# Reciprocals through DRAM in one write and four reads, with head columns ordered by half, and a new order of the work on four engines

## The diff under test

The four writes of the reciprocals, one for each tile of 128 tokens, become one write of all 128 partitions (`z_all` has 32 rows for it instead of 16). The columns of the denominators' mask are ordered so that the heads of the lower 64 partitions of z come first, then those of the upper 64; so one read fills both halves of two chunks, and four reads take the place of eight. The semaphore counts follow. Beside that the calls in the programs of TensorE, ScalarE, VectorE and GpSimd are put in another order, in the first batch, in the body and in the last batches; no call is added or taken out. The denominators of a batch move from the end of its body to the start of the next.

```diff
@@ -49,7 +49,8 @@
     denmask = np.zeros((P, NC, DW))
     for j in range(NC):
         for s in range(2):
-            denmask[D * s:D * s + D, j, head_of(j, s)] = 1.0
+            h = head_of(j, s)
+            denmask[D * s:D * s + D, j, NC * (h % 2) + h // 2] = 1.0
     last = np.zeros((1, H * KVW))
     last[0] = np.tile([0.0] * D + [1.0] * (KVW - D), H)
     out = np.zeros((P + 1, H * KVW))
...
@@ -115,7 +116,7 @@
 
         den, recip = sb("den", [P, P]), sb("recip", [P, P])
         z = sb("z", [P, NC, T])
-        z_all = nc.dram_tensor("z_all", (H, T), F32).ap()
+        z_all = nc.dram_tensor("z_all", (DW, T), F32).ap()
         calm = sb("calm", [P, T], F32R)
         tail = sb("tail", [P, 8, T])
 
...
@@ -238,14 +239,12 @@
 
 
                 need(sp, recip_ready, b, 1, 1)
-                for t in range(NT):
-                    sp.dma_start(z_all[:, P * t:P * t + P], recip[DW * t:DW * t + H, :]).then_inc(z_out, 16)
-                need(sp, z_out, b, 16 * NT, 16 * NT)
+                sp.dma_start(z_all.rearrange("h (t n) -> t h n", t=NT), recip[:, :]).then_inc(z_out, 16)
+                need(sp, z_out, b, 16, 16)
                 for i in range(QUADS):
-                    for s in range(2):
-                        sp.dma_start(z[D * s:D * s + D, 2 * i:2 * i + 2, :],
-                                     z_all.rearrange("(c s) n -> s c n", s=2)[s:s + 1, 2 * i:2 * i + 2, :]
-                                     .to_broadcast([D, 2, T])).then_inc(z_in[i], 16)
+                    sp.dma_start(z[:, 2 * i:2 * i + 2, :].rearrange("p c n -> p (c n)"),
+                                 z_all[0:H, :].rearrange("(s a c) n -> s a (c n)", s=2, a=1)[:, :, 2 * T * i:2 * T * (i + 1)]
+                                 .to_broadcast([2, D, 2 * T])).then_inc(z_in[i], 16)
 
             def body(b, par, two):
                 load_x(b + 1)
...
@@ -546,41 +545,41 @@
...
                 ktv(0, 0)
                 ktv(0, 1)
                 project_g(0, 0, 0)
                 project_g(0, 0, 1)
-                project_g(0, 0, 2)
-                denominators(0)
 
             def body(b, par, two):
+                denominators(b - 1)
+                project_g(b - 1, 1 - par, 2)
+                transpose_x(b)
                 project_g(b - 1, 1 - par, 3)
                 project_g(b - 1, 1 - par, 4)
                 project_g(b - 1, 1 - par, 5)
-                transpose_x(b)
                 project_g(b - 1, 1 - par, 6)
                 project_g(b - 1, 1 - par, 7)
                 numerators(b - 1, 0, ybank[2:4])
...
@@ -616,33 +615,33 @@
                 project_q(b, par, 4)
                 if two:
                     tail_r(b - 2)
+                project_q(b, par, 5)
                 ktv(b, 0)
                 ktv(b, 1)
                 project_out(b - 1, 2)
                 project_out(b - 1, 3)
                 if two:
                     tail_v(b - 2)
-                project_q(b, par, 5)
+                project_out(b - 1, 4)
                 project_q(b, par, 6)
-                project_out(b - 1, 4)
+                project_q(b, par, 7)
                 project_out(b - 1, 5)
-                project_q(b, par, 7)
-                project_g(b, par, 0)
                 project_out(b - 1, 6)
                 project_out(b - 1, 7)
+                project_g(b, par, 0)
                 project_g(b, par, 1)
-                project_g(b, par, 2)
                 tail_attn(b - 1)
-                denominators(b)
 
             def final():
+                denominators(B - 2)
+                project_g(B - 2, 0, 2)
                 project_g(B - 2, 0, 3)
                 project_g(B - 2, 0, 4)
                 transpose_x(B - 1)
                 project_g(B - 2, 0, 5)
+                numerators(B - 2, 0, ybank[2:4])
                 project_g(B - 2, 0, 6)
                 project_g(B - 2, 0, 7)
-                numerators(B - 2, 0, ybank[2:4])
                 project_k(B - 1, 1, 0)
                 project_k(B - 1, 1, 1)
                 numerators(B - 2, 1, (dbank, sbank), other=True)
...
@@ -691,21 +690,21 @@
                 project_g(B - 1, 1, 2)
                 project_g(B - 1, 1, 3)
                 project_g(B - 1, 1, 4)
+                numerators(B - 1, 0, ybank[2:4])
                 project_g(B - 1, 1, 5)
-                numerators(B - 1, 0, ybank[2:4])
+                project_g(B - 1, 1, 6)
                 numerators(B - 1, 1, abank)
-                project_g(B - 1, 1, 6)
                 project_g(B - 1, 1, 7)
                 tail_x2(B - 2)
                 numerators(B - 1, 2, ybank[2:4])
                 numerators(B - 1, 3, abank)
+                tail_k(B - 2)
                 project_out(B - 1, 0)
-                tail_k(B - 2)
                 project_out(B - 1, 1)
                 project_out(B - 1, 2)
+                project_out(B - 1, 3)
                 tail_r(B - 2)
                 tail_v(B - 2)
-                project_out(B - 1, 3)
                 project_out(B - 1, 4)
                 project_out(B - 1, 5)
                 project_out(B - 1, 6)
...
@@ -1081,32 +1081,32 @@
                 tanh_g(B - 1, 3)
                 tanh_g(B - 1, 4)
                 tanh_g(B - 1, 5)
-                tanh_g(B - 1, 6)
                 norm_x1(B - 2, 0)
                 round_o(B - 1, 0)
+                take_prev_k(B - 2)
+                take_prev_r(B - 2)
                 round_o(B - 1, 1)
-                take_prev_r(B - 2)
-                take_prev_k(B - 2)
                 round_o(B - 1, 2)
                 round_o(B - 1, 3)
+                round_o(B - 1, 4)
+                take_k(B - 2)
+                tanh_g(B - 1, 6)
                 tanh_g(B - 1, 7)
-                take_k(B - 2)
-                square_k(B - 2)
-                round_o(B - 1, 4)
                 round_o(B - 1, 5)
                 take_r(B - 2)
+                square_k(B - 2)
                 round_o(B - 1, 6)
                 round_o(B - 1, 7)
                 end_take_attn(0)
                 end_take_attn(1)
+                end_prev_r(0)
                 end_prev_k(0)
-                end_prev_r(0)
+                end_prev_k(1)
                 end_prev_r(1)
-                end_prev_k(1)
                 end_relu(0)
                 norm3(B - 2)
+                end_take_r(0)
                 end_relu(1)
-                end_take_r(0)
                 end_take_r(1)
                 end_store()
 
...
@@ -1238,7 +1238,7 @@
 
             def reciprocals(b):
                 need(dve, den_out, b, 1, 1)
-                need(dve, z_out, b, 16 * NT, 0)
+                need(dve, z_out, b, 16, 0)
                 dve.reciprocal(recip[:, :], den[:, :]).then_inc(recip_ready, 1)
 
             def gate_numerator(b, c, banks):
...
@@ -1249,7 +1249,7 @@
 
             def gate_z(b, c):
                 need(dve, gn_ready, b, NC, c + 1)
-                need(dve, z_in[c // 2], b, 32, 32)
+                need(dve, z_in[c // 2], b, 16, 16)
                 dve.tensor_tensor(o[:, c, :], th[:, c, :], z[:, c, :], ALU.mult).then_inc(o_ready, 1)
 
             def moments_attn(b):
...
@@ -1426,9 +1426,9 @@
                 reciprocals(0)
 
             def body(b, par, two):
-                rest_xt(b, par)
                 if two:
                     moments_x1(b - 2, par)
+                rest_xt(b, par)
                 gate_numerator(b - 1, 0, ybank[2:4])
                 gate_numerator(b - 1, 1, ybank[2:4])
                 elu_k(b, 0)
...
@@ -1449,29 +1449,28 @@
                 elu_k(b, 7)
                 gate_numerator(b - 1, 6, (dbank, sbank))
                 gate_numerator(b - 1, 7, (dbank, sbank))
+                gate_z(b - 1, 4)
                 elu_q(b, 0)
-                gate_z(b - 1, 4)
                 elu_q(b, 1)
+                moments_x(b + 1)
                 if two:
                     shift_k(b - 2)
                     shift_r(b - 2)
-                moments_x(b + 1)
+                gate_z(b - 1, 5)
                 elu_q(b, 2)
+                elu_q(b, 3)
                 take_ktx(b, 0)
                 take_ktx(b, 1)
-                elu_q(b, 3)
-                gate_z(b - 1, 5)
                 gate_z(b - 1, 6)
                 elu_q(b, 4)
+                elu_q(b, 5)
                 gate_z(b - 1, 7)
+                take_ksum(b, 0)
+                take_ksum(b, 1)
                 if two:
                     mix(b - 2)
-                take_ksum(b, 0)
-                take_ksum(b, 1)
-                elu_q(b, 5)
+                    moments_mix(b - 2)
                 elu_q(b, 6)
-                if two:
-                    moments_mix(b - 2)
                 elu_q(b, 7)
                 norm_x(b + 1)
                 moments_attn(b - 1)
...
@@ -1529,14 +1528,14 @@
                 moments_x1(B - 2, 0)
                 gate_numerator(B - 1, 0, ybank[2:4])
                 gate_numerator(B - 1, 1, ybank[2:4])
+                gate_z(B - 1, 0)
+                gate_z(B - 1, 1)
```

(159 more changed lines are left out.)

## What the kernel has to compute

```
x = x + LN(attn(LN(x)))
x = x + LN(ffn(LN(x)))

attn: q, k, v, g = x@Wq, x@Wk, x@Wv, x@Wg + bg      (16 heads of 64)
      q, k = elu(q) + 1, elu(k) + 1;  g = sigmoid(g)
      kv = sum_n k[n,d] v[n,e];  z = 1 / clip(q . sum_n k[n], 1e-6)
      out = ((q * 64**-0.5) @ kv) * z * g;  return out @ Wo
ffn:  xr, xk = mixes of x and x shifted by one token
      r = sigmoid(xr @ W_r);  k = relu(xk @ W_k)**2;  return r * (k @ W_v)
```

## The kernel as it stood

| | before |
|---|---|
| time, median of 3 (lowest to highest) | 364.44 us (362.78 to 366.93) |
| the profiled execution's own time | 360.85 us |
| its span | 359.0 us |
| TensorE matmul busy | 339.1 us, 94%, 2271 instructions |
| TensorE weight load busy | 243.0 us, 68% |
| VectorE busy | 287.4 us, 80% |
| ScalarE busy | 268.8 us, 75% |
| GpSimd busy | 241.8 us, 67% |
| 16 DMA engines, queue of SyncE | 26.03 MB, 30.1% |
| granted clock of TensorE, mean | 0.99 |

### Profiler output for the unedited kernel

How to read it: one execution, slowest core, us unless ns; L and a number is a source line. 1 busy time by engine, 2 the same in 40 slices (tenths; PEclk the granted TensorE clock), 3 DMA queues, 4 the chain that set the end, 5 groups by cost and what they waited for, 6 DMA issues and landing times. The chain is left out here.

```text
span 359.0 us, 7656 instructions
## 1 busy us (share of the span) xinstructions
PE 339.1 (94%) x2271; PEld 243.0 (68%) x2271; DVE 287.4 (80%) x691; ACT 268.8 (75%) x476; POOL 241.8 (67%) x252
## 2 busy tenths in 40 slices
PE   5999999999999999999999999999999989997753
PEld 4776667775888578875788477865788458754533
DVE  5877399769987899869887899779986898579665
ACT  6976786668976898679876898679868897658322
POOL 2481469926976678946976677856975479826833
PEclk9999999999999999999999999999999999999996
DMA  7500190009300580009200670019100750066001
GB/s 259 144 3 1 46 231 22 1 6 222 73 0 3 124 204 0 3 18 229 79 0 0 146 179 0 0 42 238 47 3 4 171 123 4 2 160 136 3 1 58
DMA packets 26752, 26.79 MB, mean 75 GB/s; under 512 B 3553, under 2 KB 18017, under 8 KB 26722
## 3 DMA queue, kind: packets, MB, share of 16 engines
q1 hardware_dynamic: 26048, 26.03, 30.1%
q10 hardware_dynamic: 674, 0.40, 0.4%
HBM read 24.06 MB, written 2.36 MB: 74 GB/s over the span
## 5 line engine op out<-in xcount | busy, mean ns | idle before, releaser
L1632 POOL TENSOR_TENSOR k_lo<-k,k_hi 128x512 fp32r<-128x512 f32 x64 | 88.0, 1399 | 28.1 <-ACT k_hi L801 27.9
L1638 POOL TENSOR_TENSOR o_lo<-gate_out,o_hi 128x512 fp32r<-128x512 f32 x64 | 86.3, 1377 | 13.0 <-ACT o_hi L834 13.0
L809 ACT ACTIVATE e<-bank,minus 128x512 f32<-128x512 f32 x64 | 43.5, 686 | 22.7 <-PE bank L280 21.8
L1253 DVE TENSOR_TENSOR gate_out<-gate_out,z 128x512 f32<-128x512 f32 x64 | 54.5, 888 | 0.5 <-DMA z<-z_all 0.2
L278 PE MATMUL bank<-xt_hi,whi 128*128 128x512 f32 x128 | 53.7, 419 | 0.0
L1215 DVE SCALAR_TENSOR_TENSOR q<-e,bank 128x512 f32<-128x512 f32 x64 | 43.5, 682 | 12.5 <-ACT e L809 11.7
L820 ACT ACTIVATE gate_out<-bank,bias 128x512 f32<-128x512 f32 x64 | 42.1, 689 | 13.9 <-PE bank L280 13.5
L280 PE MATMUL bank<-xt_hi,wlo 128*128 128x512 f32 x128 | 50.7, 396 | 0.0
L279 PE MATMUL bank<-xt_lo,whi 128*128 128x512 f32 x128 | 50.6, 396 | 0.0
L795 ACT ACTIVATE e<-bank,minus 128x512 f32<-128x512 f32 x64 | 42.3, 684 | 8.7 <-PE bank L280 8.5
L1209 DVE SCALAR_TENSOR_TENSOR k<-e,bank 128x512 f32<-128x512 f32 x64 | 42.6, 684 | 3.5 <-ACT e L795 3.0
(11 more groups left out here) (124 smaller groups left out, 688.4 us busy)
## 6 DMA issues: line engine op xcount, KB each, us to landing
z<-z_all SPq DMA_DIRECT2D x64, 256.0 KB, 5.4
x_res<-in_L_attn_x_dram SPq DMA_DIRECT2D x8, 256.0 KB, 7.1
x_in<-in_L_attn_x_dram SPq DMA_DIRECT2D x7, 256.0 KB, 6.9
out_dram<-y_out SPq DMA_DIRECT2D x6, 256.0 KB, 6.9
tail<-in_L_attn_Wk_dram SPq DMA_DIRECT2D x1, 512.0 KB, 4.8
tail<-in_L_attn_Wq_dram SPq DMA_DIRECT2D x1, 512.0 KB, 5.8
tail<-in_L_attn_Wg_dram SPq DMA_DIRECT2D x1, 512.0 KB, 6.6
tail<-in_L_attn_Wv_dram SPq DMA_DIRECT2D x1, 512.0 KB, 7.4
```

Of the source, the lines that this page charges most:

```text
L809: act.activation(e[:, c % RING, :], ybank[c % 2][:, :], ACT.Exp, bias=minus1[:, 0:1]).then_inc(eq_ready, 1)
L1253: dve.tensor_tensor(o[:, c, :], th[:, c, :], z[:, c, :], ALU.mult).then_inc(o_ready, 1)
L1632: pool.tensor_tensor(k_lo[:, i % RING, :], k[:, i % RING, :], k_hi[:, i % RING, :].bitcast(F32), ALU.subtract).then_inc(klo_ready, 1)
L1638: pool.tensor_tensor(o_lo[:, c % RING, :], o[:, c, :], o_hi[:, c % RING, :].bitcast(F32), ALU.subtract).then_inc(olo_ready, 1)
```

## Timing with the edit

The edit cost 62.2% of the run time.

| | before | after |
|---|---|---|
| time, median (lowest to highest) | 365.35 us of 4 (362.78 to 366.93) | 592.36 us of 4 (591.01 to 593.22) |
| ratio to before, 95% interval | | 1.622 (1.611 to 1.633) |
| span of the profiled execution | 359.0 us | 589.9 us |
| TensorE matmul busy | 339.1 us, 94% | 387.7 us, 66% |
| VectorE busy | 287.4 us, 80% | 282.5 us, 48% |

A forecast was written before the change was run, and what follows sets the result against it. The prediction took TensorE, and the hand-overs among the engines, to bound the kernel. From 364.4 us it took 2 us for the new order and 1 us in the last batch: 361.4 us, range 355.5 to 367 us.

The forecast's parts named there:

- Eight reads issued in 5.15 us become four of about 2.6 us: Path of the reciprocals: fewer reads, with fewer writes, should make the last chunks ready some 3.8 us sooner.
- One write of about 0.45 us for four of 1.71 us: Path of the reciprocals: four writes issued in 1.71 us were to become one of about 0.45 us.
- Off the path in seven batches: In seven batches with work beneath the transfers, their shorter path was not to count; VectorE's z products had waited 0.2 us.
- The new order gains 2 us in the body: Reordered calls were to remove a tenth of TensorE's 17.9 us of waits, 0.3 us a batch, 2 us in all.
- the whole forecast gain of 3 us: The two gains subtracted from 364.4 us: 2 us from the new order and 1 us in the last batch.
- The last batch gains 1 us: In the last batch, first two products ahead of two gate numerators, with z sooner, should start about 1 us earlier.
- a cap: ScalarE's normalization of the batch before, just ahead of its first rounding, was said to limit the last batch's 1 us.
- The way to be slower: Mix and moments on VectorE wait for the previous tail product, emptying TensorE's queue 0.6 us in seven batches: 368.6 us.
- four fifths: How busy VectorE, ScalarE and GpSimd were said to stay in the 45 us windows from 70 to 250 us.

## Review

### Why the prediction was wrong

The main cause of the outcome is the shape of the four reads that bring z, the broadcast reciprocals, back from DRAM. The outermost dimension of their source is the two halves of the heads, and each read then runs on 2 of the 16 DMA engines: while only reads are under way the engines' share is 0.13 and they move 52 GB/s. A read of 512 KB takes 10.2 us. VectorE waited 147.6 us for z and 57.7 us for x, which is queued behind it, and the kernel lost 227.0 us. With the reads alone split by half again, so that each leads with 64 partitions, the kernel took 365.72 us (ratio 1.003 to before). With these transfers and the old order of calls it took 585.04 us. With reads of the same number and size that lead with 4 and with 16 blocks it took 444.00 and 366.38 us.

Point by point:

- **"Eight reads issued in 5.15 us become four of about 2.6 us, so the last chunks are ready some 3.8 us sooner."** This is the step that failed. It took the time to issue the reads for the time until their data is there, and it took for granted that twice the bytes in one transfer move at the same rate. The leading size of the access pattern, which the change takes from 64 to 2, was not costed. The four reads took 12.3 to 19.8 us to issue and 10.2 us each to land. Where the reads do spread, over sixteen leading blocks, the four are issued in 2.46 us, as forecast, but the last chunk is hardly sooner. The reads of the last batch keep the DMA engines busy until about 328.6 us in the kernel before, 10.7 us after the first was issued, and until about 331.7 us with sixteen blocks, 10.1 us after. The engines are full in between, so the bytes set the end and not the issues (windows of both kernels, in the columns length, busy us of TensorE, weight load, VectorE, ScalarE and GpSimd, granted clock, DMA share, GB/s; the first two rows are the kernel before, the others the one with sixteen blocks; the share can read a little over 1 when all engines are busy):

```profile
320.00:328.00 8.00, 6.38 (x45) 2.63 (x44) 7.61 (x18) 5.90 (x12) 3.71 (x6) 1.00 1.05 230
328.00:329.00 1.00, 0.74 (x3) 0.27 (x2) 1.00 (x3) 1.00 (x3) 1.00 (x2) 1.00 0.58 121
...
324.00:330.00 6.00, 4.51 (x25) 2.17 (x21) 5.85 (x16) 2.94 (x7) 2.13 (x5) 1.00 1.04 229
331.00:332.00 1.00, 0.98 (x12) 0.10 (x4) 0.31 (x1) 1.00 (x2) 0.27 (x1) 1.00 0.68 152
```

- **One write of about 0.45 us for four of 1.71 us.** It took 0.60 us, and the first read followed it 2.54 us after its issue began (244.16 to 246.70), against 2.78 us before (315.14 to 317.92). That saves 0.24 us and not 1.3, since most of the time lies between the end of the issue and the first read, which waits for the write to land.
- **Off the path in seven batches.** That was true of the old transfers, for which VectorE waited 0.2 us in the whole run, and was wrongly carried over to the new ones. Slack is a number: in a steady batch before, the first product with z comes 6.7 us after the first read (206.33 - 199.65), and a chunk that takes 12.2 us (258.93 - 246.70) is beyond it.
- **The new order gains 2 us in the body.** Not seen. With the reads by half, and so with the order, the write and the head order of the change, the kernel is at 1.003 (0.997 to 1.010) of before, where the whole forecast gain of 3 us would be 0.992. Of the 17.9 us that TensorE's weight loads waited for k and for the gate between 70 and 295 us, 1.6 us went away (12.2 and 4.1 us against 13.7 and 4.2), about the tenth that was guessed. But the batches did not come closer: 40.11 us between the first reads of neighbouring steady batches (121.39 to 281.81 us) against 39.92 us (119.72 to 279.38 us), and 39.91 us against 38.54 us to the last one. Where the waits went was not isolated, and the profiled execution of the kernel before (360.85 us) was faster than each of its timed runs, so small differences between the two profiles are not safe.
- **The last batch gains 1 us.** With the reads by half, the first product starts 5.03 us after the first read of the last batch and not 5.88 us, nearly the 1 us forecast. It comes too early to be of use. The prediction had named a cap, ScalarE's normalization of the batch before, which runs just ahead of the first rounding. It starts 5.84 us after the first read, against 5.71 before, as it waits for GpSimd (rows below, kernel with the reads by half), and the rounding comes behind it. The eight remainders on GpSimd begin after 8.10 us (7.95 before) and end after 20.83 us (20.20 before). So the cap took all of the gain.

```profile
327.56 1.65 ACT L871 ACTIVATE tail<-x_res,nmr,rstd 128x128 f32<-128x128 f32 x4 [1.44 <-POOL nmr L1600]
329.12 0.62 ACT L834 ACTIVATE o_hi<-gate_out 128x512 fp32r<-128x512 f32 x1
```

- **The way to be slower, the mix product and its moments ahead of the last two q tiles on VectorE, 368.6 us.** That order is in the kernel with the reads by half, which took 365.72 us. The real loss was none that the prediction had weighed.

Three of the prediction's readings were off, and none of them bears on the loss. GpSimd was busy 29.8 to 33.2 us in the windows of 45 us, seven tenths and not four fifths. On TensorE q tile 6 had stood ahead of the output projections 4 to 7 before and now stands behind projection 4; only tile 7 moved ahead. On VectorE the mix product had stood ahead of the last three q tiles before; only its moments moved ahead of tile 6.

Two costs follow from the slow reads and are not separate causes; both are gone with the reads by half. SyncE's queue goes in order: the store behind the reads took 17 us to issue and x was there about 44.7 us after the first read. And TensorE, waiting for up to 14.4 us at a time for VectorE, was granted a clock of 0.62 in the window of 10 us in which such a pause ended; its mean fell from 0.99 to 0.81. The 22 us of the loss that the two waits leave may come from that, but no run took it apart.

### What to carry to other kernels

Before merging transfers, read the leading size of both access patterns and not only the bytes: the merge with a 2 in front gave up 14 of 16 engines, whatever it saved in issues. Check it in the profile by the DMA share while the transfer runs and by the packet counts. To serve two groups of partitions with a broadcast, two transfers that each lead with their 64 partitions (365.72 us) beat one that leads with the two groups (592.36 us). Ask also what a merge can gain: here the 16 engines were full during the reads already (a share of 1.05 in the last batch), and merged reads that spread gained nothing that was measured (366.38 us against 364.15 before).

### What the runs showed of the hardware beside that

- On 2 and on 4 engines each engine moved the same, and on 16 it moved less. In the last batch, where the reads have the queue to themselves, one of 512 KB lands every 10.2 us on 2 engines (52 GB/s, 26 each) and every 5.1 us on 4 (103 GB/s by bytes and time, 26 each). On 16, full at a share of 1.04 to 1.05, they move 229 to 230 GB/s, 14 each, with reads of 256 KB and rows of 2048 bytes as with reads of 512 KB and rows of 4096 bytes. So the reads on 2 engines ran at 0.23 of the full rate and not at an eighth; what limits the sixteen was not tested.
- A slow transfer holds up its queue as well as its buffers: the store that took 0.44 to 0.59 us to issue took 8.1 to 8.7 us behind reads on 4 engines and about 17 us behind reads on 2.
